# TensorE's second gather tile behind the segment sums, VectorE's message add ahead of the compares

## The edit

TensorE gathers the second tile of group i+1 in group i, directly behind the segment sums of group i, where it had gathered both tiles of group i+2 at the end; the first tile of i+2 stays at the end. VectorE selects and reduces each tile by itself: the first ahead of the add of the segment sums, the second behind it. VectorE's add of the products to the messages moves ahead of `pair_low`. No operation is added or removed.

```diff
-            def select(r, i, h, b):
-                for z, tile in enumerate(TILES[b]):
-                    v.wait_ge(r.y, fetched(h, b) + z + 1)
-                    d.scalar_tensor_tensor(psY[z], ...).then_inc(r.sel, 1)
-                for z, tile in enumerate(TILES[b]):
-                    v.wait_ge(r.sel, 2 * fetched(h, b) + z + 1)
-                    d.tensor_reduce(G[:, b, tile, 0:F], psY[z].rearrange("p r f -> p f r"), AX, ALU.add).then_inc(r.sel, 1)
+            def select(r, i, h, b, z):
+                tile = TILES[b][z]
+                v.wait_ge(r.y, fetched(h, b) + z + 1)
+                d.scalar_tensor_tensor(psY[z], ...).then_inc(r.sel, 1)
+                v.wait_ge(r.sel, 2 * fetched(h, b) + 2 * z + 1)
+                d.tensor_reduce(G[:, b, tile, 0:F], psY[z].rearrange("p r f -> p f r"), AX, ALU.add).then_inc(r.sel, 1)
...
             def superblock(r, i, h, b, k, kh, q, mb, qh, more):      # VectorE
                 base = v.value_load(base_row[0:1, ds(i, 1)], min_val=0, max_val=N - 1)
-                if k is not None:
-                    pair_low(k, kh, b)
                 v.wait_ge(r.sel, 2 * fetched(h, b) + 2 * len(TILES[b]))
                 v.wait_ge(r.pre[b], h + 1 + 1)
                 v.wait_ge(r.g[b], 16 * TILES[b][0] * (h + 1))
                 rows_ = G[:, b, :, 0:F]
                 d.tensor_tensor(rows_, psPre.rearrange("p (k f) -> p k f", f=F), rows_, ALU.add).then_inc(r.add[b], 1)
                 hn, bn = following(h, b)
+                if k is not None:
+                    pair_low(k, kh, b)
                 if more:
                     one_hots(r, i + 1, hn, bn)
                 if k is not None:
                     pair_outer(k, kh, b)
                 if more:
-                    select(r, i + 1, hn, bn)
+                    select(r, i + 1, hn, bn, 0)
                 v.wait_ge(r.seg[b], h + 1 + 1)
                 v.wait_ge(r.agg[bn], hn + 1)
                 cols = aggT[0:F + 1, ds(base, SPAN)]
                 d.tensor_tensor(cols, psSeg[0:F + 1, 64 * b:64 * b + SPAN], cols, ALU.add).then_inc(r.agg[b], 1)
+                if more:
+                    select(r, i + 1, hn, bn, 1)
                 if exists(r, i + 2):
                     source_one_hot(r, h + 1, b)
...
-            def gather(r, i, b):
+            def gather(r, i, g):
                 pe.wait_ge(r.soh, i + 1 + 1)
-                for g in range(len(TILES[b])):
-                    for a_ in range(SLICES):
-                        for z in range(PARTS):
-                            last = t.matmul(psY[g], SOH[:, g, a_, :], X[:, a_, z, :, :], ...)
-                    last.then_inc(r.y, 1)
+                for a_ in range(SLICES):
+                    for z in range(PARTS):
+                        last = t.matmul(psY[g], SOH[:, g, a_, :], X[:, a_, z, :, :], ...)
+                last.then_inc(r.y, 1)
...
                 last.then_inc(r.seg[b], 1)                            # TensorE, superblock
+                if exists(r, i + 1):
+                    gather(r, i + 1, 1)
                 if more:
                     products(r, hn, bn)
...
                 if exists(r, i + 2):
-                    gather(r, i + 2, b)
+                    gather(r, i + 2, 0)
...
                 gather(R[layer], 0, 0)                                # TensorE, before the loop
-                gather(R[layer], 1, 1)
+                gather(R[layer], 0, 1)
+                gather(R[layer], 1, 0)
```

More of the change, by code:

```diff
@@ L811, in source_one_hot @@
                                 qtab.unsqueeze(1).unsqueeze(3).to_broadcast([P, n, SLICES, P]), ALU.is_equal).then_inc(r.soh, 1)
-            def select(r, i, h, b):
-                for z, tile in enumerate(TILES[b]):
-                    v.wait_ge(r.y, fetched(h, b) + z + 1)
-                    d.scalar_tensor_tensor(psY[z], iota[:, 0:SLICES].unsqueeze(2).to_broadcast([P, SLICES, F]), hiS[:, tile - 8 + GT, ds(i, 1)], psY[z],
-                                           ALU.is_equal, ALU.mult).then_inc(r.sel, 1)
-                for z, tile in enumerate(TILES[b]):
-                    v.wait_ge(r.sel, 2 * fetched(h, b) + z + 1)
-                    d.tensor_reduce(G[:, b, tile, 0:F], psY[z].rearrange("p r f -> p f r"), AX, ALU.add).then_inc(r.sel, 1)
+            def select(r, i, h, b, z):
+                tile = TILES[b][z]
+                v.wait_ge(r.y, fetched(h, b) + z + 1)
+                d.scalar_tensor_tensor(psY[z], iota[:, 0:SLICES].unsqueeze(2).to_broadcast([P, SLICES, F]), hiS[:, tile - 8 + GT, ds(i, 1)], psY[z],
+                                       ALU.is_equal, ALU.mult).then_inc(r.sel, 1)
+                v.wait_ge(r.sel, 2 * fetched(h, b) + 2 * z + 1)
+                d.tensor_reduce(G[:, b, tile, 0:F], psY[z].rearrange("p r f -> p f r"), AX, ALU.add).then_inc(r.sel, 1)
             def pair_low(k, kh, b):
@@ L883, in ordered0 @@
                 source_one_hot(R[0], 0, 0)
-                select(R[0], 0, 0, 0)
+                for z in range(2):
+                    select(R[0], 0, 0, 0, z)
                 source_one_hot(R[0], 0, 1)
@@ L999, in ordered1 @@
                 source_one_hot(R[1], 0, 0)
-                select(R[1], 0, 0, 0)
+                for z in range(2):
+                    select(R[1], 0, 0, 0, z)
                 source_one_hot(R[1], 0, 1)
@@ L1464, in products @@
                 last.then_inc(r.pre[b], 1)
-            def gather(r, i, b):
+            def gather(r, i, g):
                 pe.wait_ge(r.soh, i + 1 + 1)
-                for g in range(len(TILES[b])):
-                    for a_ in range(SLICES):
-                        for z in range(PARTS):
-                            last = t.matmul(psY[g], SOH[:, g, a_, :], X[:, a_, z, :, :], start=a_ == z == 0, stop=a_ == SLICES - 1 and z == PARTS - 1)
-                    last.then_inc(r.y, 1)
+                for a_ in range(SLICES):
+                    for z in range(PARTS):
+                        last = t.matmul(psY[g], SOH[:, g, a_, :], X[:, a_, z, :, :], start=a_ == z == 0, stop=a_ == SLICES - 1 and z == PARTS - 1)
+                last.then_inc(r.y, 1)
             def superblock(r, i, h, b, k, kh, q, mb, qh, more):
```

## The computation

```python
# layer 0
x_ = jnp.concatenate([h[src], h[dst], e], axis=1)
m = jax.nn.relu(x_ @ W1 + b1) @ W2 + b2
h_new = jax.ops.segment_sum(m, dst, num_segments=h.shape[0])
# layer 1
msg = jax.nn.relu(x[src] + edge_attr @ We + be)
aggr = jax.ops.segment_sum(msg, dst, num_segments=x.shape[0])
# layers 2 and 3
msgs = norm[:, None] * x[row]
x = jax.ops.segment_sum(msgs, col, num_segments=n)
...
agg = jax.ops.segment_sum(h[s] * wn[:, None], d, num_segments=n)
```

## Baseline

| | us |
|---|---|
| median of 3 runs | 2743.52 (2739.62 to 2744.02) |
| the profiled execution | 2738.97 |
| its span in the trace | 2737.1 |
| TensorE busy | 2611.0 (95%) |
| VectorE busy | 1797.6 (66%) |
| GpSimd busy | 1158.3 (42%) |
| gather matmuls, 6090 of 300 ns | 880.8 |
| VectorE's source one-hot, 203 of 1476 ns | 299.5 |
| mean granted TensorE clock | 0.977 of full |

### Its profile

How to read it: one execution, slowest core, us unless ns; L and a number is a source line. 1 busy time by engine, 2 the same in 40 slices (tenths; PEclk the granted TensorE clock), 3 DMA queues, 4 the chain that set the end, 5 groups by cost and what they waited for, 6 DMA issues and landing times.

```text
span 2737.1 us, 59857 instructions
## 1 busy us (share of the span) xinstructions
PE 2611.0 (95%) x18663; PEld 1739.1 (64%) x18663; DVE 1797.6 (66%) x3704; ACT 420.6 (15%) x1074; POOL 1158.3 (42%) x1229
## 2 busy tenths in 40 slices
PE   6899999999999599999999999499999999999998
PEld 5688888888888488888888887333333333333333
DVE  4688888888888699999999997486531111111114
ACT  2122222222222111111111111100110000000001
POOL 4466666666666277777777776000000000000000
PEclk9999999999999799999999999599999999999999
DMA  4222322222222333333333332099999999999997
GB/s 112 50 60 59 61 59 60 61 59 60 60 59 59 62 79 77 77 78 77 77 93 77 78 78 65 1 338 363 337 341 343 355 349 347 351 352 355 350 350 267
DMA packets 376594, 447.30 MB, mean 163 GB/s; under 512 B 154575, under 2 KB 193589, under 8 KB 373290
## 3 DMA queue, kind: packets, MB, share of 16 engines
q1 hardware_dynamic: 323834, 376.76, 42.5%
q0 software_dynamic: 38784, 39.79, 8.3%
q10 hardware_dynamic: 13920, 30.00, 3.0%
HBM read 416.03 MB, written 30.36 MB: 163 GB/s over the span
## 4 chain that ended last, share of the span: by engine, by line
PE 93%; DVE 3%; DMA 2%; ACT 1%; issue 1%; SPq 0%; POOL 0%; DVEq 0%; POOLq 0%; ACTq 0%
PE bank L1472 31%; PE bank L1652 30%; PE bank L1495 11%; PE bank L1484 7%; PE bank L1459 4%; PE bank L1463 3%; PE bank L1625 2%; PE bank L1448 2%; PE bank L1656 1%; DMA arena<-in_edge_weight 1%; PE bank L1606 0%; PE bank L1601 0%; PE bank L1612 0%; ACT arena L1388 0%; PE bank L1588 0%
## 5 line engine op out<-in xcount | busy, mean ns | idle before, releaser
L1652 PE MATMUL bank<-arena 128*64 128x512 f32 (+1 forms) x4368 | 890.0, 543 | 35.4 <-DVE arena L1062 33.3
L1472 PE MATMUL bank<-arena 128*128 128x320 bf16 x6090 | 880.8, 300 | 7.8 <-DVE arena L810 7.8
L1472 PEld LDWEIGHTS bank<-arena 128*128 128x128 bf16 x6090 | 597.6, 98 | 249.5 <-DVE arena L810 9.3
L646 POOL DMA_INDIRECT arena<-d_p,arena x606 | 573.2, 946 | 301.5 <-issue 243.9
L646 POOL DMA_INDIRECT arena<-d_t,arena x606 | 571.6, 943 | 234.0 <-issue 190.6
L1652 PEld LDWEIGHTS bank<-arena 128*64 128x64 f32 x4368 | 316.0, 136 | 521.3 <-issue 465.2
L1107 DVE TENSOR_TENSOR arena<-bank,arena 128x256 f32<-128x256 f32 (+1 forms) x70 | 27.8, 398 | 572.4 <-PE bank L1625 572.3
L1495 PE MATMUL bank<-arena 128*128 128x150 f32 x2352 | 335.5, 291 | 0.0
L1495 PEld LDWEIGHTS bank<-arena 128*128 128x128 f32 x2352 | 319.8, 189 | 5.3
L817 DVE SCALAR_TENSOR_TENSOR bank<-arena,bank 128x320 f32<-128x320 f32 x404 | 222.8, 552 | 145.7 <-PE bank L1472 145.6
L810 DVE TENSOR_TENSOR arena<-arena,bank 128x1280 bf16<-128x1280 f32 x203 | 299.5, 1476 | 0.0
(11 more groups left out here) (200 smaller groups left out, 1596.2 us busy)
## 6 DMA issues: line engine op xcount, KB each, us to landing
arena<-d_w SPq DMA_DIRECT2D x312, 1024.0 KB, 8.7
arena<-d_code SPq DMA_DIRECT2D x203, 128.0 KB, 3.1
d_w<-arena ACTq DMA_DIRECT2D x24, 1024.0 KB
arena<-in_edge_attr SPq DMA_DIRECT2D x101, 128.0 KB
arena<-d_p,arena POOLq DMA_INDIRECT x606
arena<-d_t,arena POOLq DMA_INDIRECT x606
arena<-d_rec SPq DMA_DIRECT2D x588, 4.0 KB
arena<-d_q SPq DMA_DIRECT2D x202, 11.8 KB
```

What stands on the lines that cost most here:

```text
L646: g.indirect_dma_start(G[:, b, j, 0:F], None, table, bass.IndirectOffsetOnAxis(ap=idx[:, b, j:j + 1], axis=0)).then_inc(r.g[b], 16)
L1472: last = t.matmul(psY[g], SOH[:, g, a_, :], X[:, a_, z, :, :], start=a_ == z == 0, stop=a_ == SLICES - 1 and z == PARTS - 1)
L1652: last = t.matmul(banks[t_ % 4][F * (n % 2):F * (n % 2) + F, 0:w_], old[:, n, :], right, start=n < 2, stop=False)
```

## Timing with the edit

Slower: a run takes 3.2% more time than it did.

| | before | after |
|---|---|---|
| median, us | 2741.1 (2739.62 to 2744.02, 8 runs) | 2830.2 (2828.13 to 2833.69, 8 runs) |
| ratio | | 1.0325, 95% interval 1.0314 to 1.0337 |
| span of the profiled execution, us | 2737.1 | 2824.2 |

What follows compares the result with a forecast made beforehand. The prediction took TensorE as the bound inside both edge loops. Some 202 groups at 0.45 us made 91 us, added to 2743.5 us for a forecast of 2834 us, range 2785 to 2868.

Steps and rivals of the forecast that it cites:

- TensorE bounds the loops, so moving its work gains nothing by itself: Both edge loops: TensorE is busy the whole 200 us window of the second layer, VectorE 93%; the order must keep TensorE fed.
- From the second tile to the next first tile 5.06 us: Second layer, from second tile's start: 2.38 us to select, 0.56 select, 0.44 reduce, 1.48 one-hot, about 0.20 to next gather.
- a ring of 8.05 us: Second layer's cycle of one-hot, first tile, segment sums, second tile, select, reduce: 5.06 + 2.07 + 0.92 us, against a 7.56 us period.
- the last handover: From the source one-hot's end to the next gather: about 0.20 us, estimated from a 0.25 us gap in the kernel before.
- TensorE stalls 0.47 us a group: Before the next gather, TensorE has 4.57 us of work during VectorE's 5.06 us and stalls about 0.47 us.
- The transposes of the first layer lengthen both orders alike: First layer: the transposes add the same time to the old and the new order; no size given.
- The sooner message add frees no one on this ring: VectorE's earlier add of products to messages lets no engine on the one-hot, gather, segment sums, select, reduce cycle start sooner.
- the add and ReLU stay hidden: VectorE's message add and the ReLU were hidden in the old order and remain so in the new; no size given.
- Small waits at segment sums and products removed: With shorter handovers, the earlier add also removes TensorE waits, some 0.1 us a group: 2725 us; faster 8%.

## Review

### Why the prediction was right

**The cause.** The kernel is slower (2830 us, where it took 2741) because the second gather tile now stands behind the segment sums while one VectorE operation still makes the one-hot of both tiles. Until then that operation, which stands behind the select and the reduce of the second tile, had 3.42 us of TensorE work to hide behind: segment sums, products and weights' records (the matmuls that build the dense matrix). Behind the segment sums the second tile leaves it 2.41 us, products and records alone, and VectorE's part, from the tile's end through select, reduce and one-hot to the next gather, takes 2.84 us. TensorE stands still for the 0.43 us between, group after group. In the first layer a second wait of the same kind adds to it, told below. Shown by undoing just that tie: with the one-hot made tile by tile, the first ahead of the second tile's select, and the tile left where the change put it, the kernel took 2746 us (ratio to before 1.0023), and the second layer's group 7.60 us, where the change had 7.97 and the kernel before 7.56.

**The forecast 2834 us; the measured 2830.** That is a loss of 91 us forecast and 89 measured. Point by point:

- *TensorE bounds the loops, so moving its work gains nothing by itself.* Half held. TensorE was busy 200.00 us of 200 in the second layer before and 192.37 after, at the same granted clock of 1.00, and the new order lost time by waits. But the busy share hid that TensorE's steps could get shorter. From the starts of its blocks, without the waits, the new order needs about 7.97 us a group in the first layer and 7.51 in the second, where the old one took 8.20 and 7.56. An estimate from these sums: the new order with no wait at all would take some 28 us less than the kernel before. No run shows that, and why the steps are shorter is open.
- *From the second tile to the next first tile 5.06 us, a ring of 8.05 us in the second layer.* Measured in one group, 4.93 and 7.93: 2.40 us from the tile's start to the select, 1.00 for select and reduce, 1.48 for the one-hot, 0.05 to the next gather; then 2.09 for the first tile and 0.91 for the segment sums. The term that was off was the last handover, taken as 0.20 us from a gap of 0.25 in the kernel before; it was 0.06 us in 201 of the 202 waits for the one-hot. In that gap TensorE was still busy with the weights' records, whose last matmuls ended as the gather began, so it bounded the handover from above and did not measure it.
- *TensorE stalls 0.47 us a group, in both layers.* The prediction's own terms give 0.49 and not 0.47 (5.06 less 4.57, and 8.05 less 7.56), and its sum then took 0.45 without a reason; with 0.49 for 202 groups it would have been 2842 us. In the second layer the gather starts 1.98 us behind the records, which themselves take 1.55 us: 0.43 us. The net is 0.41 us by the mean periods. In the first layer it starts 1.95 us behind them, 0.40 us of stall.
- *The transposes of the first layer lengthen both orders alike.* This step failed, on two counts that cancelled. The transposes, by which TensorE turns the segment one-hot for the products of the first layer, need the segment one-hot's compares, which stand behind the message add and `pair_low` on VectorE. Two gather tiles (4.14 us) used to stand between the source one-hot and the transposes; now one does (2.09 us), and the compares come about 0.2 us late. With the compares moved ahead of `pair_low` the kernel took 2799 us and the first layer's group 8.36 us in place of 8.65: 0.29 us a group belong to this second wait. Against that, TensorE's own steps got shorter: from the start of the segment sums to the next block 1.08 us became 0.92, and from the products to the records 0.99 became 0.89 (means over some 70 groups), 0.26 us together. So of the 0.40 us of stall at the source one-hot the first layer loses only 0.16 net (8.36 against 8.20), and not the 0.47 that was carried over from the second. The sum of both, 0.45, came out as forecast by luck. In the second layer, which has no transposes, the reading was right by its mechanism.
- *The sooner message add frees no one on this ring, the add and ReLU stay hidden.* Half right. Alone, in the old order, the move does nothing (2741.6 us, ratio 1.0006). In the new order they are not hidden without it: with the tile moved and `pair_low` left in front of the add, the kernel took 2873 us, and the segment sums waited for the ReLU in all 71 groups of a 600 us stretch of the second layer, up to 0.6 us. They stay hidden because of the add's move, which is worth 43 us there. The prediction had not read their distance to the segment sums: in the changed kernel the ReLU ends 1.3 us behind the one-hot, and the segment sums start 2.1 us behind it; with `pair_low` ahead of the add the ReLU ends 2.4 us behind it and the segment sums start at 2.5.
- *Small waits at segment sums and products removed, about 0.1 us a group, as the way to a faster kernel.* The size was right for the second layer (0.92 and 0.95 us became 0.91 and 0.86), but it is not the add that brings it: with the add moved alone both steps stayed as they were, in both layers. It comes with the tile's move. In the second layer it gains nothing, as TensorE then waits for VectorE; in the first it is the 0.26 us above.

A wait in TensorE's queue holds up what stands behind it. In the first layer of the changed kernel the transposes waited until 611.29 us for the copy beside the segment one-hot; the segment sums behind them, whose ReLU had ended at 610.20, started at 611.77. The Trainium skill, "TensorE: Matmul & The Clock Gate", in "Step-by-step: what each phase is for", has it that only weight loads are pulled ahead and "The MATMULs themselves stay in program order". This case's trace agrees by that row. The Trainium skill, "Perfetto Trace Analysis", in "Optimization Strategy", reads a gap that repeats on the engine that should be full as a possible lack of buffers. This case fits in part: the wait for the one-hot stood in 81 groups of the 700 us from 150, at most 0.5 us each, and it went once each half of the one-hot buffer was refilled by itself. A second buffer was not tried.

GpSimd, whose fetches take 6 times about 1.25 us of a group, was no cause: it waited longer in the changed kernel (0.74 us in one group of the second layer where it had 0.36, 1.45 us in the first where it had 1.09), and the tile-by-tile one-hot gave the time back without touching its order.

### What to carry to other kernels

Before a part of a full engine's work is moved, list for each other engine's chain what it hides behind between its last input and the next use of its output, and subtract the moved part: here 3.42 us of cover became 2.41, and VectorE's chain of 2.84 us stuck out by 0.43. When a job is split in two on the consumer's side, split its producer too, or the first half waits for everything that the second half's producer waits for. And do this sum for each chain that crosses the moved part and for each stage separately; here three chains (source one-hot, segment one-hot, ReLU) crossed it, and one stage's forecast was right only because two errors cancelled. A busy share of 100% does not say that an engine's steps are at their shortest: compare starts, as the steps of an engine that was busy 99.8% of the first layer's window got 0.26 us a group shorter here.

### What the runs showed of the hardware beside that

In this kernel a VectorE operation that waits for the result of the one directly in front of it starts later than one whose wait is for an older result. With both tiles' selects first and the reduces behind them, a reduce started 0.47 us behind the select in front of it (1410.76 to 1411.23); with select and reduce of the same tile in a row it was 0.59 us (1453.08 to 1453.67). The reduce started 0.03 us behind the select's end, where it had started 0.09 us ahead of it. It is 0.12 us a tile, and on the ring it is part of the 4.93 us. It was so each time: in 1200 us of the two edge loops all 289 reduces of the changed kernel started 34 or 35 ns behind the end of their select, and the 153 first reduces of the kernel before 88 to 94 ns ahead of the end of the select in front.
